# Cross attention with experts: scores by half rows, a part of the mask by GpSimd, six probability buffers

## The diff under test

The score product is done head by head: two heads of a pair lie in rows 0 to 50 and 64 to 114 of the stacks, each is a product of 51 rows and 256 columns into its own bank, and the zeroed halves of the queries are gone. For chunks 2, 3, 6 and 7 of the 13 the transposed mask is kept as exp(-1e9*mask); ScalarE takes the exponential of the scores straight from PSUM and GpSimd multiplies it by that factor, in place. There are six buffers for the exponentials, and the value product follows its scores by four slots, where it was three. Some of the small steps are at other slots. The repeat of the calculation for extreme inputs uses no GpSimd products.

```diff
-CHOOSE_SLOTS = [17, 19]
+CHOOSE_SLOTS = [16, 17]
...
-COMBINE_SLOT = 23
+COMBINE_SLOT = 22
...
+POOL_AFTER = {9: "rstd", 15: "rnorm", 18: "ediff"}
+RSIM_SLOT = 14
+SPLIT_SLOT = 23
+SHIFT_SLOT = 32
+POOL_CHUNKS = (2, 3, 6, 7)
+PROBS = 6
+PV_LAG = 4
...
+    KROWS = PARTS + len(TERMS) * HD
+    RT = P // 2
+    ROW0 = [PARTS + sum(PARTS - i for i in range(kp)) * HD for kp in range(PARTS)]
+    QDMAS = 4 * len(TERMS)
+    KDMAS = 4 * PARTS
...
-        kstack_flat = sb("kstack", [KROWS, PAIRS * KV], BF16)
+        kstack_flat = sb("kstack", [P, PAIRS * KV], BF16)
         kstack = kstack_flat[:, :].rearrange("r (p k) -> r p k", p=PAIRS)
-        qstack = sb("qstack", [KROWS, B, PAIRS, 2, S], BF16)
+        qstack = sb("qstack", [P, B, PAIRS, S], BF16)
         vals = sb("vals", [P, NCH, H, HD + 1])
         masked = sb("masked", [P, BUFFERS, 4 * S])
-        probs = sb("probs", [P, BUFFERS, 4 * S])
+        probs = sb("probs", [P, PROBS, 4 * S])
+        factor_sums = sb("factor_sums", [P, B * len(POOL_CHUNKS)])
...
-            LAG = NB
+            LAG = PV_LAG
+            by_pool = [not exact and n % NCH in POOL_CHUNKS for n in range(B * SLOTS)]
+            pooled = [sum(by_pool[:n + 1]) for n in range(B * SLOTS)]
+            added = [n + 1 - pooled[n] for n in range(B * SLOTS)]
...
-                    for t, (kp, _) in enumerate(TERMS):
+                    for kp in range(PARTS):
                         if b == 0 and hg == 0:
                             sp.wait_ge(*((kcopy_done, kp + 1) if kp < PARTS - 1 else (ksplit_done, 1)))
-                        for pair in (2 * hg, 2 * hg + 1):
-                            sp.dma_start(kstack[t * PR:(t + 1) * PR, pair, :],
-                                         kpart[kp][pair * PR:(pair + 1) * PR, :]).then_inc(ks_in[hg], 16)
+                        times = PARTS - kp
+                        for head in range(HG * hg, HG * hg + HG):
+                            pair, a = head // 2, head % 2
+                            row = RT * a + ROW0[kp]
+                            sp.dma_start(kstack[row:row + times * HD, pair, :],
+                                         each_row(kpart[kp][head * HD:(head + 1) * HD, :], times)
+                                         ).then_inc(ks_in[hg], 16)
...
                     for i in range(PARTS):
-                        sp.dma_start(qstack[CROW + i:CROW + i + 1, b].rearrange("o p a s -> o (p a) s"),
-                                     shift_part[i][:, :]).then_inc(shift_in, 16)
+                        for a in range(2):
+                            row = RT * a + i
+                            sp.dma_start(qstack[row:row + 1, b], shift_part[i][a:H:2, :]).then_inc(shift_in, 16)
...
-                    for qp, t in sorted((qp, t) for t, (_, qp) in enumerate(TERMS)):
-                        pool.wait_ge(qhalf_ready, 2 * (qp + 1))
-                        for pair in (2 * hg, 2 * hg + 1):
-                            pool.dma_start(qstack[t * PR:(t + 1) * PR, :, pair],
-                                           qhalf[qp][pair * PR:(pair + 1) * PR]).then_inc(qs_in[hg], 16)
+                    for qp, kp in sorted((qp, kp) for kp, qp in TERMS):
+                        pool.wait_ge(qsplit_done, qp + 1)
+                        times = PARTS - kp
+                        for head in range(HG * hg, HG * hg + HG):
+                            pair, a = head // 2, head % 2
+                            row = RT * a + ROW0[kp] + qp
+                            pool.dma_start(qstack[row:row + times * (HD - 1) + 1:times, :, pair],
+                                           qpart[qp][head * HD:(head + 1) * HD, :].rearrange("d (b s) -> d b s", b=B)
+                                           ).then_inc(qs_in[hg], 16)
...
+                def weigh(g):
+                    ch = g % NCH
+                    k = KEYS[ch]
+                    f = maskT[0:k, ch, :]
+                    f4 = bass.AP(f.tensor, f.offset, [list(f.ap[0]), [0, 4], list(f.ap[1])])
+                    p4 = probs[0:k, g % PROBS, :].rearrange("p (h s) -> p h s", h=4)
+                    pool.wait_ge(exp_done, g + 1)
+                    nc.gpsimd.tensor_tensor(p4, p4, f4, ALU.mult).then_inc(weighted, 1)
...
+                for b in range(B):
+                    for slot in range(SLOTS):
+                        g = b * SLOTS + slot
+                        if b > 0 and slot in POOL_AFTER:
+                            after_attention(b - 1, POOL_AFTER[slot])
+                        if b == 0 and slot == RSIM_SLOT:
+                            root_sim()
+                        if b + 1 < B and slot == SPLIT_SLOT:
+                            split_keys(b + 1)
+                        if b + 1 < B and slot == SHIFT_SLOT:
+                            split_shift(b + 1)
+                        if by_pool[g]:
+                            weigh(g)
+                for step in ("rstd", "rnorm", "ediff"):
...
                 def products(b, hg, ch, to):
                     k = KEYS[ch]
                     for j in range(2):
                         pair = 2 * hg + j
-                        last = nc.tensor.matmul(to[0:k, j * BANK:(j + 1) * BANK],
-                                                kstack[:, pair, ch * P:ch * P + k],
-                                                qstack[:, b, pair].rearrange("r a s -> r (a s)"),
-                                                start=True, stop=True)
+                        for a in range(2):
+                            rt = slice(RT * a, RT * a + KROWS)
+                            last = nc.tensor.matmul(to[0:k, a * BANK + j * S:a * BANK + (j + 1) * S],
+                                                    kstack[rt, pair, ch * P:ch * P + k], qstack[rt, b, pair],
+                                                    start=True, stop=True, tile_position=(RT * a, 0))
                     return last
...
+                        if by_pool[g - 2]:
+                            pe.wait_ge(exp_done, g - 1)
+                        else:
+                            pe.wait_ge(masked_done, added[g - 2])
...
-                    pe.wait_ge(exp_done, g + 1)
+                    if by_pool[g]:
+                        pe.wait_ge(weighted, pooled[g])
+                    else:
+                        pe.wait_ge(exp_done, g + 1)
                     k = KEYS[ch]
                     for j in range(4):
+                        at = (j % 2) * BANK + (j // 2) * S
                         last = nc.tensor.matmul(pv[32 * j:32 * j + HD + 1, 0:S], vals[0:k, ch, 4 * hg + j, :],
-                                                probs[0:k, g % NB, j * S:(j + 1) * S], start=(ch == 0),
+                                                probs[0:k, g % PROBS, at:at + S], start=(ch == 0),
                                                 stop=(ch == NCH - 1), tile_position=(0, 32 * j))
...
+                        if not exact and c0 in POOL_CHUNKS:
+                            n_sum = (b * len(POOL_CHUNKS) + POOL_CHUNKS.index(c0)) // 2
+                            nc.scalar.activation(to, misc[0:k, 0:(c1 - c0) * S], ACT.Exp, scale=MASK_SCALE,
+                                                 accum_out=factor_sums[0:k, n_sum:n_sum + 1]).then_inc(act_took, 1)
...
                 def exps(g):
                     k = KEYS[g % NCH]
-                    act.wait_ge(masked_done, g + 1)
-                    if g >= NB:
-                        act.wait_ge(pv_done, g - NB + 1)
-                    nc.scalar.activation(probs[0:k, g % NB, :], masked[0:k, g % NB, :], ACT.Exp).then_inc(exp_done, 1)
+                    if g >= PROBS:
+                        act.wait_ge(pv_done, g - PROBS + 1)
+                    if by_pool[g]:
+                        act.wait_ge(scored, g + 1)
+                        nc.scalar.activation(probs[0:k, g % PROBS, :], score[g % 2][0:k, :], ACT.Exp).then_inc(exp_done, 1)
+                    else:
+                        act.wait_ge(masked_done, added[g])
+                        nc.scalar.activation(probs[0:k, g % PROBS, :], masked[0:k, (added[g] - 1) % NB, :],
+                                             ACT.Exp).then_inc(exp_done, 1)
...
-                    if kind == "q" and i == B * S // BANK - 1:
-                        for part in range(PARTS):
-                            act.wait_ge(qsplit_done, part + 1)
-                            for a in range(2):
-                                nc.scalar.activation(qhalf[part][:, :, a, :],
-                                                     qpart[part].rearrange("p (b s) -> p b s", b=B), ACT.Copy,
-                                                     scale=half[:, a:a + 1]).then_inc(qhalf_ready, 1)
...
-                    if g >= NB:
-                        dve.wait_ge(exp_done, g - NB + 1)
-                    last = masked_scores(score[g % 2], g % NB, ch)
+                    n = added[g] - 1
+                    if n >= NB:
```

(61 more changed lines are left out.)

46 lines of the change are left out of this document (19 added, 27 removed).

## The computation

```python
# attention, for each batch
qh, kh, vh = heads(layernorm(x) @ Wq + bq), heads(ctx @ Wk + bk), heads(ctx @ Wv + bv)
scores = einsum('bhqd,bhkd->bhqk', qh, kh) / sqrt(128) + mask * -1e9
x = x + (softmax(scores) @ vh) @ Wo + bo
# experts: 8 of 512 hidden units, the best two of each token
y = layernorm(x)
gate = l2norm(y @ Wp.T) @ l2norm(sim).T / temperature        # top 2, softmax -> comb
x = x + sum over experts of comb * (gelu(y @ W1 + b1) @ W2 + b2)
```

## Baseline

| | |
|---|---|
| time, median of 3 runs | 523.61 us (519.28 to 524.06) |
| span of the profiled execution | 522.1 us |
| TensorE matmul busy | 445.9 us (85%) |
| TensorE weight load busy | 220.1 us (42%) |
| VectorE busy | 387.9 us (74%) |
| ScalarE busy | 323.6 us (62%) |
| GpSimd busy | 79.0 us (15%) |
| chain that ended last | PE 68%, DVE 15%, issue 7%, DMA 5%, ACT 3% |

### One profiled run, no edit

How to read it: one execution, slowest core, us unless ns; L and a number is a source line. 1 busy time by engine, 2 the same in 40 slices (tenths; PEclk the granted TensorE clock), 3 DMA queues, 4 the chain that set the end, 5 groups by cost and what they waited for, 6 DMA issues and landing times.

```text
span 522.1 us, 8786 instructions
## 1 busy us (share of the span) xinstructions
PE 445.9 (85%) x3270; PEld 220.1 (42%) x3270; DVE 387.9 (74%) x592; ACT 323.6 (62%) x388; POOL 79.0 (15%) x100
## 2 busy tenths in 40 slices
PE   2654599699999949999899949999899999988794
PEld 2242122123443523454464524454454545447684
DVE  3582299979878996778777996878798897846532
ACT  2552388469858854667957844577957966682250
POOL 6099001610000161000000251000000000001000
PEclk9966699579999976999999966999999999989899
DMA  7179949131442013012422011012410000000000
GB/s 200 24 126 165 171 79 362 40 93 42 80 79 71 1 19 93 2 37 56 78 41 72 0 21 29 3 42 57 82 30 12 1 2 1 0 2 11 0 1 14
DMA packets 27690, 29.26 MB, mean 56 GB/s; under 512 B 6022, under 2 KB 21756, under 8 KB 27644
## 3 DMA queue, kind: packets, MB, share of 16 engines
q1 hardware_dynamic: 24028, 24.59, 20.7%
q0 software_dynamic: 1536, 3.15, 3.8%
q10 hardware_dynamic: 2080, 0.93, 0.7%
HBM read 15.04 MB, written 0.52 MB: 30 GB/s over the span
## 4 chain that ended last, share of the span: by engine, by line
PE 68%; DVE 15%; issue 7%; DMA 5%; ACT 3%; SPq 2%; DVEq 0%; ACTq 0%
PE pv L678 17%; PE score L627 15%; PE ffn L707 12%; PE ffn L697 11%; DVE masked L1073 4%; DMA ctx_nat<-in_ctx_dram 3%; PE misc L548 2%; PE misc L564 2%; PE misc L555 2%; DVE hot L1048 2%; DMA mask_nat<-in_mask_Bx1xSxS_ff_dram 1%; DMA bias_rows<-in_L_xattn_bk_dram 1%; PE misc L544 1%; PE misc L580 1%; DVE hid L1145 1%
## 5 line engine op out<-in xcount | busy, mean ns | idle before, releaser
L1073 DVE TENSOR_TENSOR masked<-score,maskT 128x1024 f32<-128x1024 f32 (+1 forms) x208 | 248.2, 1218 | 47.2 <-PE score L627 34.6
L794 ACT ACTIVATE probs<-masked 128x1024 f32<-128x1024 f32 (+1 forms) x208 | 217.8, 1055 | 80.7 <-DVE masked L1073 76.1
L678 PE MATMUL pv<-probs,vals 128*9 128x256 f32 (+1 forms) x1664 | 135.4, 399 | 2.8 <-DVE osum L1136 1.7
L627 PE MATMUL score<-qstack,kstack 99*128 99x512 bf16 (+1 forms) x416 | 133.9, 405 | 4.2 <-DVE masked L1073 4.2
L707 PE MATMUL ffn<-w,hid 128*128 128x128 f32 x512 | 73.6, 296 | 2.1 <-DVE xs L1162 1.3
L707 PEld LDWEIGHTS ffn<-w,hid 128*128 128x128 f32 x512 | 65.2, 203 | 19.3 <-issue 14.8
L697 PE MATMUL ffn<-xn2T,w 128*128 128x256 f32 x256 | 68.2, 400 | 2.1 <-DVE hid L1145 2.0
L678 PEld LDWEIGHTS pv<-probs,vals 128*9 128x9 f32 (+1 forms) x1664 | 24.9, 89 | 97.9 <-issue 70.4
L627 PEld LDWEIGHTS score<-qstack,kstack 99*128 99x128 bf16 (+1 forms) x416 | 36.5, 103 | 52.1 <-issue 36.0
L697 PEld LDWEIGHTS ffn<-xn2T,w 128*128 128x128 f32 x256 | 44.9, 191 | 25.4 <-issue 15.5
L1162 DVE SCALAR_TENSOR_TENSOR xs<-ffn,comb,xs 128x128 f32<-128x128 f32 x64 | 22.4, 350 | 31.9 <-PE ffn L707 31.1
(11 more groups left out here) (163 smaller groups left out, 285.4 us busy)
## 6 DMA issues: line engine op xcount, KB each, us to landing
kstack<-kpart SPq DMA_DIRECT2D x192, 50.0 KB, 2.2
mask_nat<-in_mask_Bx1xSxS_ff_dram SPq DMA_DIRECT2D x24, 256.0 KB, 3.3
ctx_nat<-in_ctx_dram SPq DMA_DIRECT2D x4, 768.0 KB
qstack<-w POOLq DMA_DIRECT2D x48, 64.0 KB, 5.7
w<-in_L_ffn_W_dram SPq DMA_DIRECT2D x1, 2048.0 KB, 8.4
xs<-in_x_dram ACTq DMA_DIRECT2D x1, 512.0 KB, 7.1
out_dram<-xs SPq DMA_DIRECT2D x4, 128.0 KB, 1.9
mask_nat<-in_mask_Bx1xSxS_ff_dram SPq DMA_DIRECT2D x4, 65.0 KB, 1.9
```

What stands on the lines that cost most here:

```text
L627: last = nc.tensor.matmul(to[0:k, j * BANK:(j + 1) * BANK], kstack[:, pair, ch * P:ch * P + k], qstack[:, b, pair].rearrange("r a s -> r ( ...
L678: last = nc.tensor.matmul(pv[32 * j:32 * j + HD + 1, 0:S], vals[0:k, ch, 4 * hg + j, :], probs[0:k, g % NB, j * S:(j + 1) * S], start=(ch ...
L794: nc.scalar.activation(probs[0:k, g % NB, :], masked[0:k, g % NB, :], ACT.Exp).then_inc(exp_done, 1)
L1073: return nc.vector.tensor_tensor(masked[0:k, buffer, :].rearrange("p (h s) -> p h s", h=4), scores[0:k, :].rearrange("p (h s) -> p h s", h ...
```

## A guess before measuring

TensorE was taken to set the pace from about 64 to 440 us, VectorE close behind. 523.6 less 45 for score products plus 5 given back made 484 us, rounded, between 465 and 508; faster by over 1%: 0.86.

## On the chip

The edit cost 6.3% of the run time.

| | before | after |
|---|---|---|
| time, median | 521.62 us (4 runs) | 554.92 us (552.9 to 555.77, 4 runs) |
| ratio to before | | 1.063, 95% interval 1.058 to 1.068 |
| span of the profiled execution | 522.1 us | 551.2 us |
| TensorE, VectorE, ScalarE, GpSimd busy | 446, 388, 324, 79 us | 418, 333, 312, 262 us |

The kernel became 33 us slower. These are groups of the page after (part 5): line, engine, operation, shapes and count, then busy time, mean ns of one, and the idle time before them with what ended it.

What follows compares the result with a forecast made beforehand.

Steps and rivals of the forecast that it cites:

- GpSimd gets 64 products, 133 us in all, in a stage that stays above 300: GpSimd in the main stage: each product of 1,024 elements should take 2.1 us, from a subtraction of 1,601 taking 3.24 us.
- some 2 us: At the kernel's start: some 2 us given back for more and smaller copies of shift rows and queries.
- The saving of the score product: TensorE's score product, 0.43 us a chunk: two halves at the same time save 0.215 us, 45 us over 208 chunks.
- nearly all of it on the path: TensorE's score products: nearly all of the 45 us saved would shorten the kernel.
- Six buffers hide the latency: Value products: each comes four chunks after its scores, and six buffers hide that latency; no cost given.
- Small operations will wait behind GpSimd, but VectorE has room: Small VectorE operations on SBUF will wait behind GpSimd, but VectorE, losing 78 us of additions, has room; no cost given.
- The GELUs ahead of chunk 2: Chunk 2, read from PSUM by ScalarE behind four GELUs, with only two score banks for TensorE: about 3 us given back.
- few more: TensorE's clock: a few more us given back where a less busy TensorE is granted a lower clock.
- The named danger: Score halves run one after the other at 0.43 us, GpSimd's products delay VectorE: about 530 us; slower by over 1%: 0.08.

## Afterwards

### Why the prediction was wrong

The forecast was 484 us, faster; measured were 554.9 us, 6.3% slower. The sum was 45 us of gain and 5 us given back.

**The main cause** is GpSimd's share. The same kernel without GpSimd's multiplications, with the mask added by VectorE in all chunks, took 515.8 us, so they and the exponentials that go with them cost 39 us. Most of it falls at the start: slot 12 of the first batch begins at 93.4 us with them and at 66.9 us without, 26.5 us earlier. GpSimd works its list in order, 96 copies of queries stand in it ahead of the first multiplication and take 52.1 us to issue, and TensorE waited 22.1 us for that multiplication. With the first 8 multiplications on VectorE, the copies untouched, slot 12 began at 69.9 us and the kernel took 537.6 us.

**"GpSimd gets 64 products, 133 us in all, in a stage that stays above 300": this step failed.** It set busy time against the length of the stage, and priced the doubled number of copies at "some 2 us". The size of a product was near (2.37 us measured, 2.1 forecast). But GpSimd was idle only on average: the trace before had 24.3 us of copies on it, up to 50.2 us, and the diff doubled their count and put a product behind them that TensorE needs at slot 6. What counts for an engine that works in order is when it reaches the first thing that somebody waits for. Spreading the copies between the products gave only 4 us, for each block of 24 took 12.9 us and made the next product late.

**The saving of the score product: its size was right, partly by luck, and a cost beside it was left out.** The forecast halved a product of 0.43 us. That was a piece of the chain: from score product to the next instruction it was 0.53 us before, and 0.32 us after. So the two heads of a pair do run at the same time, and the saving was the forecast 0.21 us a slot, where half of 0.53 would have been 0.27. The Trainium skill, TensorEngine Tiling (Array Packing), section Theoretical Speedup, gives up to 2x for a contraction of 64 rows or fewer. By that rule, the trace agrees: 133.9 us of busy score products before and 86.8 after are a factor of 1.5.

With the half rows alone and all else as before, the kernel took 497.0 us, 24 us less and not 45. The forecast said "nearly all of it on the path". The profiled executions, 27.1 us apart, show the rest. Behind 139 products that are no value products, most of them over the full array, the score product began about 0.10 us later than before, 12.8 us in all. The first score product of the kernel began 3.2 us later. TensorE's time without work grew by 6 us, from 76 to 82, the late start in it. So the largest missing term is the dearer step from a full-size product to one of half rows, which the sum had at nothing. Nobody tested why it is dearer.

**"Six buffers hide the latency": true of the latency, not of its price.** With a lag of four the end of a head group comes a slot later, and the steps that hang on it had to move. Without GpSimd's products, the kernel with the lag of four, six buffers and moved steps took 515.8 us and the one with the old lag and slots 497.0 us. The change moved seven steps of the list of side steps, and the sum had no term for them.

**"Small operations will wait behind GpSimd, but VectorE has room": the effect was right and its weight wrong.** Room on average is no help when the waiting operation stands ahead of what TensorE needs. The combination of the experts' weights took 9.4 us beside GpSimd's split of the keys, and TensorE stood still for 9.3 us. With the split held back until it was done it took 2.3 us, and the kernel 544.8 us, 10 us less. The kernel before had most of this already: TensorE waited 13.2 us in all for the combination before and 19.0 after, so some 6 us of the loss at most are due to it. The Trainium skill, SBUF — State Buffer, section Who interferes with whom, says that a VectorE instruction with two SBUF inputs contends with a GpSimd instruction that reads SBUF, and one in a two-port mode with GpSimd altogether, where the first to issue keeps the other out for the whole instruction. By that rule, the trace agrees: a product of two SBUF tiles with 2 elements a row took 3.07 us beside a GpSimd pass and 0.16 us without, and the mask's addition, which reads its scores from PSUM, took at most 1.23 us throughout.

**The GELUs ahead of chunk 2** were priced at 3 us, once. It was a wait of 3.45 us in each of two batches, after which TensorE went on at its lower clock level, and slots 0 to 3 of these batches took 11.6 us where without GpSimd's products they took 8.3. Putting the GELUs at slot 48 made the kernel 10 us slower, so the place before was not the worst.

**The start and the clock.** "Some 2 us at the start" was 4.0 us (first score product at 51.0 us, from 47.0). The "few more" for a lower clock never entered the sum, whose 5 us are the 2 and the 3; the granted clock of the profiled executions was 0.91 before and 0.89 after, and no run prices that.

**The named danger**, that the halves run one after another, didn't happen; the kernel got slower another way, past the 530 us given for it.

The parts, by the ratios to before: 24 us gained by the half rows (0.955), 17 us lost to lag, buffers and moved steps (0.988 less 0.955), 39 us lost to GpSimd's share (1.063 less 0.988), 33 us lost in all. The profiled executions with and without GpSimd's share are 34.8 us apart. Of these, 26.5 lie ahead of slot 12 of the first batch and 6.6 are the two stalls at chunk 2, where a score tile is freed by ScalarE behind four GELUs; 1.7 are left, spread over the rest.

### What to carry to other kernels

Before work goes to an idle engine, read its list in order of time: what stands ahead of the first result that the busiest engine needs, and how long each item holds it. In a schedule placed slot by slot, price the moves that a change forces on its neighbours as terms of their own, for here they took back most of a real gain. And when an instruction gets a new form, measure not only the instruction but the step into it from each neighbour: here 139 steps of 0.10 us took back more than a quarter of what the form saved.

### What the runs showed of the hardware

- GpSimd's multiplication of 128x1,024 floats takes 2.37 us, VectorE's 1.21 to 1.23 us where GpSimd doesn't compute beside it.
- Four products of 51 rows and 256 columns in two halves of the array held TensorE for 0.32 us up to the next product, two of 99 rows and 512 columns for 0.53 us. Behind four products of 128x128 the half-row product began after 1.07 us, the one of 99 rows after 0.97 us.
- Issuing a copy from GpSimd held it for 0.55 us, whether 16 KB or, before, 64 KB (0.52 us). Twice the copies with a quarter of the bytes each cost it twice the time, 52.1 us for 24.3.
- VectorE's multiplication of two SBUF tiles was as fast as ever beside those copies (1.22 to 1.23 us, four times), and took 4.04 us where a GpSimd addition of 2.35 us ran beside it.
- Filling 3 rows of 6,404 words took GpSimd 5.4 us, and 3 further rows as much again, so that the first transposition began at 12.85 us and not at 8.95.
